# Two layers on eight cores: other load order at the start, other filler schedule in the second attention, six gather buffers and later gathers in the last stage

## The diff under test

At the start the constants' loads are moved behind the loads of x, except one identity matrix with a semaphore of its own; the value weights no longer wait for the second tile of x, and tile 6 of x no longer waits for the value weights; a small activation runs ahead of the first normalisation. In the second attention the value bias has two buffers, the fillers are laid out over all 16 steps of a query block with one layout for the first three blocks and one for the last, and VectorE evacuates them at other steps; `o_scale` comes ahead of the bias multiplication of its step, and the routing operations go to other steps, two at a time in some. In the last stage there are 6 gather buffers where there were 4; 2 of the 8 loads from `yp_d` are issued ahead of the last two row stores where there were 8, and each of the other 6 waits for a tile's gathers; the gathers of tile t wait for the shared product of tile t - 3.

```diff
-NRG = 4
+NRG = 6
-    bvp = fv(104.25, 128)
+    bvp = [fv(104.25, 128), fv(118.5, 128)]
     def sync_prog(e):
-        (loads of ident_bf, ident_f32, tri3, ctab, ctok, erow)
         for t in range(NT):
-            if t == 2:
+            if t == 1:
+                e.dma_start(out=ident_bf[:], in_=Hd["ident_bf"].ap()).then_inc(id_ld, 16)
+            if t == 4:
                 e.dma_start(out=wr_b, in_=rep("w_router")).then_inc(wr_ld, 16)
-            if t == 7:
+            if t == 5:
                 e.dma_start(out=bvb, in_=rep("bv")).then_inc(bt_ld, 16)
+            if t == 8:
                 e.dma_start(out=relf, in_=Hd["rel"].ap()).then_inc(rel_ld, 16)
+                (loads of ident_f32, tri3, ctab, ctok, erow)
-            if t == 6:
-                e.wait_ge(wv_ld, 64)
...
-                for t in range(NYT):
+                for t in range(2):
                     e.dma_start(out=yt[t], in_=yp_r[t]).then_inc(yt_ld[t], 16)
             e.wait_ge(d_rb, n + 1)
             e.dma_start(out=rows_r[tile_of(n)], in_=rowsb[n % 2]).then_inc(rw_st[n % 2], 16)
+        for t in range(2, NYT):
+            e.wait_ge(rg_ld[(t - 2) % NRG], rg_had[(t - 2) % NRG] + 64)
+            e.dma_start(out=yt[t], in_=yp_r[t]).then_inc(yt_ld[t], 16)
     def gpsimd_prog(e):
-        e.wait_ge(x_ld[1], 16)
         (loads of wv0)
...
             if t >= NRG:
                 e.wait_ge(d_cb, rows_done(t - NRG))
+            if t >= 3:
+                e.wait_ge(p_y, t - 2)
             (four gathers of tile t)
     # fillers
-    FILL_V = (3, 3, 1, 3, 1, 3, 5, 5, 4, 4, 0, 0, 0, 0, 0, 0)
-    FILL_K = (1, 1, 2, 1, 2, 1, 0, 0)
+    FILL_V = ((6, 2, 2, 2, 2, 2, 2, 0, 6, 3, 3, 2, 0, 0, 0, 0), (6, 0, 3, 0, 3, 0, 6, 3, 3, 3, 3, 2, 0, 0, 0, 0))
+    FILL_K = ((0, 1, 1, 1, 1, 1, 1, 2, 0, 1, 1, 1, 1, 2, 1, 1), (0, 2, 1, 2, 1, 2, 0, 1, 1, 1, 1, 1, 2, 1, 0, 0))
+    KQ_EV = ((7, 15), (5, 13))
     # ScalarE, ahead of the first normalisation
+        e.wait_ge(g_z, 1)
+        a(e.activation(tb1, mh1, AF.Identity, bias=mh1[:, 0:1], scale=mh1[:, 0:1]))
     # VectorE, a step of the attention loop
+            if s % 16 == 1 and s >= 16:
+                o_scale(s // 16 - 1)
             e.wait_ge(a_ex, s + 1)
             e.tensor_tensor(av_, av_, est[hp % 2][:, :, f0:f0 + 512], ALU.mult).then_inc(d_bm, 1)
-            if hp + 1 < NP and s % 16 in (4, 12):
+            if hp + 1 < NP and s % 16 in KQ_EV[qb // 3]:
                 (evacuate a key or query block)
-            if hp + 1 < NP and s % 16 == 9:
+            if hp + 1 < NP and s % 16 == 11:
                 v_evac(e, hp + 1, (s % 64) // 16, 7)
-            if s % 16 == 1 and s >= 16:
-                o_scale(s // 16 - 1)
-            if s >= 5 and not routed and s % 16 not in (1, 4, 9, 12) and not hold:
-                (one routing operation)
+            for _ in range(0 if s < 5 or s % 16 in (1, 2, 11) or s % 16 in KQ_EV[qb // 3] else 2 if s % 16 in (6, 10, 14) else 1):
+                (one routing operation, if any is left and none is held)
```

More of the change, by code:

```diff
@@ L157, in build_program @@
     sumw = small(1); bqp = small(16); rec6 = small(12); mv1 = small(4); bst1 = small(12); va1 = small(2); ln1 = small(1)
-    r10 = small(1); r1 = small(1); n1 = small(1); bq1 = small(16); rec8 = small(16); nb1 = small(1); mh1 = small(1)
+    r10 = small(1); r1 = small(1); n1 = small(1); bq1 = small(16); rec8 = small(16); nb1 = small(1); mh1 = small(1); tb1 = small(1)
     I32 = mybir.dt.int32
@@ L271, in build_program @@
     sem = nc.alloc_semaphore
-    cst = sem("cst")
+    cst = sem("cst"); id_ld = sem("ident_ld")
     x_ld = [sem("x_ld%d" % i) for i in range(8)]; wr_ld = sem("wr_ld"); bt_ld = sem("bt_ld"); rel_ld = sem("rel_ld"); rel_st = sem("rel_st")
@@ L282, in build_program @@
     xg_ld = [sem("xg_ld%d" % i) for i in range(NXG)]; rw_st = [sem("rw_st0"), sem("rw_st1")]
-    rg_ld = wn_ld; rg_had = 64
+    rg_ld = [wn_ld[0], wn_ld[1], wn_ld[2], wn_ld[3], es_ld[0], es_ld[1]]; rg_had = (64, 64, 64, 64, 128, 128)
     yt_ld = [x_ld[0], x_ld[1], x_ld[2], x_ld[3], x_ld[4], x_ld[5], x1_st[1], x1_st[2]]; yt_had = (32, 32, 32, 32, 32, 32, 80, 80)
     yo_st = [sem("yo_st%d" % i) for i in range(2)]
-    bv1_ld = sem("bv1_ld")
+    bv1_ld = [sem("bv1_ld0"), rel_ld]; bv1_had = (0, 16)
     g_ld = [sem("g_ld%d" % i) for i in range(2)]; u_ld = [sem("u_ld%d" % i) for i in range(2)]; wd_ld = sem("wd_ld")
@@ L336, in sync_prog @@
     def sync_prog(e):
[L337 to L341, removed]
         for t in range(NT):
-            if t == 2:
+            if t == 1:
+                e.dma_start(out=ident_bf[:], in_=Hd["ident_bf"].ap()).then_inc(id_ld, 16)
+            if t == 4:
                 e.dma_start(out=wr_b, in_=rep("w_router")).then_inc(wr_ld, 16)
-            if t == 7:
+            if t == 5:
                 e.dma_start(out=bvb, in_=rep("bv")).then_inc(bt_ld, 16)
+            if t == 8:
                 e.dma_start(out=relf, in_=Hd["rel"].ap()).then_inc(rel_ld, 16)
-            if t == 6:
-                e.wait_ge(wv_ld, 64)
+                for nm, hh in (("ident_f32", ident_f32), ("tri3", tri3)):
+                    e.dma_start(out=hh[:], in_=Hd[nm].ap()).then_inc(cst, 16)
+                e.dma_start(out=ctab, in_=Hd["ctab"].ap()).then_inc(cst, 16)
+                e.dma_start(out=tokid, in_=Hd["ctok"].ap()).then_inc(cst, 16)
+                e.dma_start(out=erow, in_=Hd["erow"].ap()).then_inc(cst, 16)
             if t >= 8:
@@ L376, in sync_prog @@
                 e.wait_ge(g_c1, NT)
-                e.dma_start(out=bvp, in_=bv1_of(0)).then_inc(bv1_ld, 16)
+                e.dma_start(out=bvp[0], in_=bv1_of(0)).then_inc(bv1_ld[0], 16)
+                e.wait_ge(d_nm, 3 * 12)
+                e.wait_ge(p_kv, 12)
+                e.dma_start(out=bvp[1], in_=bv1_of(1)).then_inc(bv1_ld[1], 16)
             if t + 3 < NT:
@@ L401, in sync_prog @@
         for hp in range(1, NP):
-            e.wait_ge(d_v1, 4 * hp)
-            e.dma_start(out=bvp, in_=bv1_of(hp)).then_inc(bv1_ld, 16)
+            if hp + 1 < NP:
+                e.wait_ge(d_v1, 4 * hp)
+                e.dma_start(out=bvp[(hp + 1) % 2], in_=bv1_of(hp + 1)).then_inc(bv1_ld[(hp + 1) % 2], 16)
             if hp == 5:
@@ L464, in bias @@
                                      ).then_inc(es_ld[hp % 2], 16)
-        e.wait_ge(cst, 96)
+        e.wait_ge(cst, 80)
         e.wait_ge(rel_st, 16)
@@ L702, in qk0 @@
             i.then_inc(p_qk, 1)
-        e.wait_ge(cst, 96)
+        e.wait_ge(id_ld, 16)
         for t in range(NT):
@@ L1026, in pe_l1 @@
                     fill_v = vals(hp + 1, b)
-                for _ in range(FILL_V[q]):
+                for _ in range(FILL_V[b // 3][q]):
                     next(fill_v)
-                if q % 8 == 0:
-                    fill_k = kq(hp + 1, 2 * b + q // 8)
-                for _ in range(FILL_K[q % 8]):
+                if q in (1, 9 if b < 3 else 7):
+                    fill_k = kq(hp + 1, 2 * b + q // 7)
+                for _ in range(FILL_K[b // 3][q]):
                     next(fill_k)
@@ L1417, in v_evac @@
         if g == 0:
-            e.wait_ge(bv1_ld, 16 * (hp + 1))
+            e.wait_ge(bv1_ld[hp % 2], bv1_had[hp % 2] + 16 * (hp // 2 + 1))
             if hp >= 2:
@@ L1422, in v_evac @@
         e.tensor_tensor(o.rearrange("p (t h) w -> p t h w", h=2), bank(b).rearrange("p (t h w) -> p t h w", t=4, h=2),
-                        bc(bvp.rearrange("p (h w) -> p h w", h=2), 1, 4), ALU.add).then_inc(d_v1, 1)
+                        bc(bvp[hp % 2].rearrange("p (h w) -> p h w", h=2), 1, 4), ALU.add).then_inc(d_v1, 1)
     def kq_evac(e, hp, i, b):
@@ L1716, in dve_l1 @@
             e.tensor_tensor(av_, av_, est[hp % 2][:, :, f0:f0 + 512], ALU.mult).then_inc(d_bm, 1)
-            if hp + 1 < NP and s % 16 in (4, 12):
-                kq_evac(e, hp + 1, 2 * ((s % 64) // 16) + s % 16 // 12, 6)
-            if hp + 1 < NP and s % 16 == 9:
+            if hp + 1 < NP and s % 16 in KQ_EV[qb // 3]:
+                kq_evac(e, hp + 1, 2 * qb + s % 16 // 12, 6)
+            if hp + 1 < NP and s % 16 == 11:
                 v_evac(e, hp + 1, (s % 64) // 16, 7)
-            if s % 16 == 1 and s >= 16:
-                o_scale(s // 16 - 1)
-            if s % 16 == 2 and s >= 80:
+            if s % 16 == 3 and s >= 80:
                 o_add(s // 16 - 1)
-            if s in (78, 93, 109, 125):
-                o_add((s - 77) // 16)
-            if s >= 5 and not routed and s % 16 not in (1, 4, 9, 12) and not hold:
[L1728 to L1732, removed]
+            if s in (78, 94, 110, 126):
+                o_add((s - 78) // 16)
+            for _ in range(0 if s < 5 or s % 16 in (1, 2, 11) or s % 16 in KQ_EV[qb // 3] else 2 if s % 16 in (6, 10, 14) else 1):
+                if not routed and not hold:
+                    at = next(routing, 0)
+                    hold = at == "rank"
+                    routed = at == 0
+                    if routed:
```

(9 more changed lines are left out.)

## The program it belongs to

```python
# layer 0
xn = layernorm(x)
q, k, v = split(xn @ Wqkv.T + bqkv)           # 16 heads of 64
qp, kp = relu(q @ proj), relu(k @ proj)       # linear attention, causal, chunks of 128
attn0 = heads(causal_linear(qp, kp, v)) @ Wout.T + bout
ffn0 = xn, with the 1536 best-scored of 2048 tokens replaced by gelu(xn @ w_block)
x = x + attn0 + ffn0
# layer 1
xn = layernorm(x)
attn1 = softmax(q @ k.T / 8 + rel_bias) @ v   # 16 heads, full 2048 x 2048
shared = (silu(xn @ sgT) * (xn @ suT)) @ sdT  # hidden width 2048
routed = sum over 4 chosen of 16 experts of w * expert(xn)   # hidden width 256
x = x + attn1 + shared + routed
```

## Where the time went without the edit

| | |
|---|---|
| device time, median of 3 runs | 1779.56 us (1778.68 to 1781.37) |
| the profiled execution's own time | 1770.18 us |
| its span, slowest core (core 1) | 1768.6 us |
| spans of the eight cores | 1720.7 to 1768.6 us |
| busy: TensorE, VectorE, ScalarE | 87%, 60%, 49% |
| 0 to 30 us | TensorE busy 3.03 us, DMA share 0.87, 188 GB/s |
| 780 to 860 us (second attention) | TensorE busy 72.10, VectorE 72.69, ScalarE 70.32 us |
| 1660 to 1690 us (last stage) | TensorE busy 15.60 us, granted clock 0.61, DMA share 0.68 |
| 1710 to 1730 us (last stage) | TensorE busy 20.00 us, granted clock 1.00, DMA share 0.90, 282 GB/s |
| L1119, shared down product, whole | 512 matmuls, 117.3 us busy |
| L1805, one routed row set onto a tile | 1280 ns on VectorE |
| L1815, the product onto a tile | 1220 ns on VectorE |

### Profiler output for the unedited kernel

How to read it: one execution, slowest core, us unless ns; L and a number is a source line. 1 busy time by engine, 2 the same in 40 slices (tenths; PEclk the granted TensorE clock), 3 DMA queues, 4 the chain that set the end, 5 groups by cost and what they waited for, 6 DMA issues and landing times.

```text
span 1768.6 us, 41330 instructions; the slowest of 8 cores (1720.7 to 1768.6 us)
## 1 busy us (share of the span) xinstructions
PE 1543.7 (87%) x14902; PEld 870.3 (49%) x14902; DVE 1058.3 (60%) x1923; ACT 861.5 (49%) x1032; POOL 558.0 (32%) x608
## 2 busy tenths in 40 slices
PE   3999978988865989998998987899989999997498
PEld 1444445555532444444454544466656665664143
DVE  4769156666534888889888888233333333332578
ACT  2535434444244888888988899222322322331000
POOL 1100043444210011111122123355455554542633
PEclk9999989999997999999999999999999999999699
DMA  8422622344276595765968127657477576445765
GB/s 191 128 51 37 105 78 74 91 108 94 70 181 154 73 136 98 92 102 73 129 96 91 48 37 216 185 144 189 128 185 180 146 168 155 133 149 187 242 214 202
DMA packets 128595, 228.16 MB, mean 129 GB/s; under 512 B 53840, under 2 KB 71632, under 8 KB 125968
## 3 DMA queue, kind: packets, MB, share of 16 engines
q0 software_dynamic: 96112, 141.66, 42.3%
q1 hardware_dynamic: 32288, 83.87, 13.9%
HBM read 328.57 MB, written 75.90 MB: 229 GB/s over the span
## 4 chain that ended last, share of the span: by engine, by line
PE 57%; ACT 12%; issue 9%; DVE 8%; DMA 8%; POOL 3%; SPq 1%; DVEq 0%; ACTq 0%; another core or an unknown queue 0%; POOLq 0%
PE ps L1088 12%; ACT arena L1303 10%; PE ps L1062 7%; PE ps L700 6%; PE ps L1119 5%; PE ps L990 5%; PE ps L976 4%; DVE arena L1716 3%; PE ps L1074 3%; PE ps L945 3%; DMA arena<-x 3%; DMA arena<-xn_d,arena 2%; PE ps L677 2%; PE ps L822 2%; PE ps L961 2%
## 5 line engine op out<-in xcount | busy, mean ns | idle before, releaser
L1303 ACT ACTIVATE arena<-ps 128x1024 bf16<-128x1024 f32 x512 | 503.4, 1026 | 93.1 <-PE ps L976 73.7
L1716 DVE TENSOR_TENSOR arena<-arena 128x1024 bf16<-128x1024 bf16 x512 | 345.7, 685 | 26.8 <-ACT arena L1303 25.4
L990 PE MATMUL ps<-arena 128*128 128x65 bf16 x4096 | 207.7, 194 | 67.5 <-DVE arena L1716 53.1
L990 PEld LDWEIGHTS ps<-arena 128*128 128x128 bf16 x4096 | 153.2, 97 | 182.1 <-issue 181.8
L1088 PE MATMUL ps<-arena 128*128 128x512 bf16 x1024 | 236.7, 385 | 3.7 <-DVE arena L1771 2.0
L976 PE MATMUL ps<-arena 64*128 64x512 bf16 x1024 | 201.0, 388 | 17.3 <-ACT arena L1303 10.9
L1062 PE MATMUL ps<-arena 128*128 128x128 bf16 x2592 | 157.9, 219 | 16.6 <-ACT arena L1192 16.6
L1062 PEld LDWEIGHTS ps<-arena 128*128 128x128 bf16 x2592 | 150.2, 98 | 40.0 <-issue 25.6
L1088 PEld LDWEIGHTS ps<-arena 128*128 128x128 bf16 x1024 | 101.3, 99 | 129.2 <-issue 12.8
L945 PE MATMUL ps<-arena 128*128 128x512 bf16 x448 | 153.2, 383 | 2.4 <-issue 2.4
L1198 ACT ACTIVATE arena<-ps 128x256 bf16<-128x256 f32 x81 | 31.0, 383 | 245.5 <-PE ps L1062 237.1
(11 more groups left out here) (200 smaller groups left out, 2191.6 us busy)
## 6 DMA issues: line engine op xcount, KB each, us to landing
rows_d<-arena SPq DMA_DIRECT2D x81, 256.0 KB
arena<-x SPq DMA_DIRECT2D x32, 512.0 KB, 4.2
wgu_d<-wexp POOLq DMA_DIRECT2D x32, 512.0 KB, 8.7
x_d<-arena SPq DMA_DIRECT2D x16, 512.0 KB, 3.0
arena<-x_d SPq DMA_DIRECT2D x16, 512.0 KB, 23.4
wdn_d<-wexp POOLq DMA_DIRECT2D x16, 512.0 KB, 7.9
yp_d<-arena SPq DMA_DIRECT2D x16, 512.0 KB, 6.5
arena<-yp_d SPq DMA_DIRECT2D x16, 512.0 KB, 6.6
```

What stands on the lines that cost most here:

```text
L990: k = e.matmul(bank(4 + h2)[:, q * VW:q * VW + 65], attn[s % 6][:, c:c + 128], vb[hp % 2][:, kc, h2 * VW:h2 * VW + 65], start=(kc == 0 and ...
L1303: e.activation(attn[s % 6], ps[:, (s % 2) * 1024:(s % 2) * 1024 + 1024], AF.Exp).then_inc(a_ex, 1)
L1716: e.tensor_tensor(av_, av_, est[hp % 2][:, :, f0:f0 + 512], ALU.mult).then_inc(d_bm, 1)
```

## Timing with the edit

New time over old: 0.9637, so faster.

The kernel after takes 1713.1 us (median of three, 1710.3 to 1722.5) where the kernel before took 1779.6 us (median of three, 1778.7 to 1781.4). The ratio is 0.9637, interval 0.9578 to 0.9696: 3.6% faster, about 65 us of 1780 (54 to 75 us by the interval). Times leave out the executions in which the cores of one die ran slow (with the one such execution of each, the medians over four are 1717.8 and 1780.5 us), and where the profiled execution of an experiment was such a one (two bias buffers, bias load ahead, old last stage), its stretches are given from the other die.

A forecast was written before the change was run, and what follows sets the result against it. The prediction saw slack in three stretches, no engine saturated in the second attention, and DMA busy at 0.87 (start) and up to 0.90 (last stage). It summed 5 + 10 + 15 = 30 us, 1779.6 to 1750 us, between 1729 and 1772.

The forecast's parts named there:

- the second bias buffer: Second attention: the second value bias buffer is worth nothing, since its load has a whole block of time.
- Second attention, the schedule: Second attention: even fillers relieve crowded steps and earlier scaling frees the accumulator; 10 us gained.
- even fillers and an earlier scaling: Second attention: the reason given for the 10 us, lighter crowded steps and an accumulator freed sooner.
- ScalarE's wait for score products: Second attention: ScalarE waits 39.8 us for score products; 10 us, a quarter of that wait, was to go.
- Last stage: Last stage: two early reads let gathers start earlier and pacing spreads them; 15 us of TensorE's 23.2 us of gaps.
- the same bytes must pass: Last stage: the same bytes at a DMA share already 0.90 at its fullest, so only 15 of 23.2 us.
- The reading of TensorE's gaps as late instructions: Last stage: gaps of up to 3.0 us, answered by no semaphore, read as instructions arriving late beside bulk traffic.
- The start: Start: value weights begin some 10 us earlier with x beside them, same bytes, DMA 0.87 busy; 5 us gained.
- The rival: Second attention: VectorE's paired routing and earlier scaling hold TensorE back, score products stay late; 1786 us; slower by over 0.2%: 0.07.
- later reads: Last stage, part of the 1786 us rival: later reads leave VectorE waiting at its end; slower by over 0.2%: 0.07.

## Review

### Why the prediction was wrong

**The largest single part of the gain, by a little, is the end of a wait that the prediction set to nothing.** The forecast was 30 us (1750 us, between 1729 and 1772); the kernel got about 65 us faster, to 1713 us. On the slowest cores of the two profiled executions the spans differ by 59.9 us: 39.0 in the second attention and 19.6 in the last stage. The attention's part is the end of one wait (18 to 24 us) and a better schedule (about 16 us). The prediction said that the second bias buffer is worth nothing, because its load has a whole block of time. That step failed. In the kernel before, the load of the value bias for the second head pair stood in SyncE's queue behind 8 MB of reads of x1, was issued at 529 us on the slowest core, and VectorE stood 21.7 to 27.0 us for it on each core, with TensorE and ScalarE behind it. Two buffers alone, on the old kernel, where they also move this load ahead of the reads, gave a ratio of 0.9846 (27 us of 1780), and one buffer with its load moved ahead of those reads gave 0.9885 (20 us). They cut the stretch from the first exponential of the second attention to the last from a median of 589.7 us to 571.8 and 565.4. "A block of time" was true of the later pairs: with one buffer and only this load moved, VectorE had no wait for a value bias left in the second attention. The chain of waits of the whole span shows it, with this load as one piece of 18.83 us; the waits were read from 620 us on, behind it:

```profile
529.16 18.83 DMA arena<-bv
```

The Trainium skill, "DMA: Bandwidth & Descriptors", section "Queues, rings and completion order", says that the descriptors SyncE issues are consumed in ring order on each DMA engine. The trace agrees: 64 KB behind 16 reads of 512 KB landed after 18.8 us.

**Second attention, the schedule: 10 us forecast, about 16 us measured.** With fillers, evacuations, scaling and routing put back in the kernel after, the stretch of the exponentials was 567.2 us (median) against 551.5. The reason given was even fillers and an earlier scaling. The runs showed that they are not enough, and that the step at which VectorE takes a key or query block out of PSUM decides. In the kernel before, VectorE asked for the block one step before TensorE had finished it, waited 23.7 us for such blocks in 360 us of the steady part (2.5 us after), and held up the bias multiplications that TensorE needed next (17.9 us of waiting before, 1.9 after). With the new fillers and the early scaling kept and the evacuations alone moved one step earlier, VectorE waited 27.7 us again and the stretch went to 582.4 us, 31 us longer; part of that can come from two routing operations that then stood in most of the same steps. ScalarE's wait for score products, which was to lose 10 of 39.8 us, went to 32.9 us.

**Last stage: 15 us forecast, 19.6 us measured on the slowest core.** The waits named were the right ones: eight reads ahead of the last row stores held the gathers for 20.2 us, now 11.6; TensorE's gaps of 23.2 us are 6.0. With the whole old last stage put back into the kernel after, the gathers waited 19.5 us and the gaps were 19.6 us on one core, and the stage took 141.2 to 146.8 us on the four cores of its die. The size was held down by the argument that the same bytes must pass at a DMA share already 0.90 at its fullest. That was no limit: in the kernel before, core 4, which had no gaps, moved 326 GB/s at a share of 1.00 in 1665 to 1690 us, and the kernel after has stretches of 25 us at 0.99 to 1.01 and 323 to 332 GB/s. The parts of the change do different things. Without the pacing (the wait of a tile's gathers for the shared product three tiles back) the cores of one die still had the stage at 118 to 122 us, as short as with it, against 125.6 to 127.2 us before on the cores without gaps: these 8 us come with the early row stores and the six buffers, which were not tried apart. On the other die the stage was 144.7 to 148.3 us without the pacing and 128.1 to 130.4 us with it. The pacing does not hold that die's stage there in every run: with the old attention schedule, pacing kept, it was 126.4 to 137.0 us. So the pacing is worth 11 us by that run and 18 us by the kernel after, on the core with the longest last stage.

**The reading of TensorE's gaps as late instructions is not borne out.** In 1645 to 1680 us of the kernel before, where core 1 made 32 matmuls in 35 us, these are all the DMA queues that moved anything (packets, MB, share of the 16 engines):

```profile
q0 software_dynamic: 1908, 6.24, 60.9%
q1 hardware_dynamic: 720, 2.62, 21.9%
```

There is no packet of an instruction queue in it. Nor is it a semaphore: the program has no wait between the 32 matmuls of a token tile. Core 4 had nearly the same traffic (9.28 MB in 35 us for 8.87) and made 164 matmuls in 1630 to 1665 us. The clock is not the start of it either: the first gaps, of 1.80 us on core 1, come while a matmul still takes 0.38 us, its time at the full clock. What stops TensorE there stays open. What is shown is that the gaps come on cores of one die more than on the other, and that they are longer without the pacing (15.9 to 24.0 us on seven cores of two kernels, 3.3 us on an eighth) than with it (4.8 to 15.2 us on twelve cores of three).

**The start: 5 us forecast, none measured.** The last value product starts at a median of 98.5 us in both kernels, and the first exponential of the second attention at 508 us before and 511 us after; no run undid the start alone. The value weights left 10.4 us earlier and took 11.3 us longer beside the tiles of x, so they landed 0.9 us later than before. The prediction had the reason in its own words (the bytes stay, DMA is 0.87 busy) and still took 5 us. The Trainium skill, "DMA: Bandwidth & Descriptors", section "Issuing engines are not separate DMA queues", says that transfers issued by different engines share the same 16 DMA engines and interleave; the trace agrees, 18.41 us against 29.70 us for the same weights.

**The rival** (1786 us, VectorE with two routing operations in a step and the scaling first holding TensorE back) did not come: TensorE's wait for the scaled block went from 10.4 to 4.0 us (620 to 1140 us) and that for the multiplications from 17.9 to 1.9 us (620 to 980 us). Nor did later reads make the last stage longer: over the cores it took 125.6 to 148.0 us before and 117.8 to 130.4 us after.

The parts measured one by one, as stretches (18 to 24 us for the bias, 16 for the schedule, 20 for the last stage, 0 for the start), add to 54 to 60 us, against 59.9 us between the slowest spans. Without the bias they add to 36 us, near the 30 that were forecast.

### What to carry to other kernels

A small load that a saturated pipeline needs soon must not stand behind bulk reads in the same queue; look for it at the seams between stages, in the chain over the whole span and not only in the steady part. In an in-order pipeline of engines, put an evacuation at the step in which its product is finished, not one before: here one step too early, with the routing operations that stood in it, cost 31 us in 448 steps. Where gathers feed the end of a kernel, try issuing them at the rate at which they are consumed, even when buffers would allow more.

### What the runs showed of the hardware

In the last stage TensorE can fall to one matmul in about 2 us for some 30 us without waiting for a semaphore that the profile shows. In 1645 to 1680 us of the kernel before, core 1 made 32 matmuls at a mean granted clock of 0.61: 1.00 (2.4 GHz) in 1645 to 1650 us and 0.50 (1.2 GHz) in 1655 to 1680 us. The gaps came first and the lower clock behind them, as single matmuls show (0.38 us at first, 0.59 us later):

```profile
1650.80 0.38 PE L1119 MATMUL ps<-arena 128*128 128x512 bf16 x1 [1.80 <-issue]
1653.71 0.59 PE L1119 MATMUL ps<-arena 128*128 128x512 bf16 x1 [2.54 <-issue]
```

Without the pacing it hit the cores of one die and not those of the other in the same execution (144.7 to 148.3 us against 118.1 to 122.3 us for the same stage). Gaps of this kind came to 15.9, 23.2, 3.3 and 23.0 us on the four cores of one die of the kernel before and to 19.3 to 24.0 us on the four of one die without the pacing. With it they came to 6.0 to 9.3 us on one die of the kernel after, to 4.8 to 7.5 us with the evacuations one step earlier, and to 5.4 to 15.2 us with the old attention schedule. On the other die they were at most 0.2 us in all five.
